# A smaller rotation table, plain first weights and a lane exchange on VectorE in an attention and expert kernel

## The chip, the cores and the metric

One Trainium2 chip; the program runs on all 8 of its NeuronCores, each with its own 4 of the 32 sequences, and no core talks to another. The time is that of the slowest core, in microseconds of the device.

## The reference

Two layers, each an attention with residual and a feed-forward part with residual, over x of shape (32, 128, 128) and a context of the same shape. The first layer, cut to what matters here:

```python
x = x + xattn0(layernorm(x), ctx, ctx)     # 16 heads of width 8
    q, k, v = xn @ Wq, ctx @ Wk, ctx @ Wv
    q, k = rope(q), rope(k)                # pairs (0,1), (2,3), ... of each head
        r1 = x1 * cos - x2 * sin           # x1 even lanes, x2 odd lanes
        r2 = x1 * sin + x2 * cos
    out = softmax(q @ k.T / sqrt(8)) @ v @ Wo
x = x + experts0(layernorm(x))             # 8 experts, the best 2 of them
x = x + xattn1(layernorm(x), ctx, ctx)     # window of 64, other rotation, biases
x = x + bitlinear_ffn(layernorm(x))        # ternary weights, 8-bit activations
```

The angles depend on the position and on the lane within a head (8 lanes), so a rotation table over 128 lanes repeats the same 8 rows 16 times.

## The kernel before

Everything is transposed: a tile has the 128 model lanes on the partitions and the 128 positions of one sequence along the free side. A unit u is one layer of one sequence (units 0 to 3 are layer 0, 4 to 7 layer 1). Each engine runs an instruction list that is written out by hand; the engines meet at semaphores, each list is strictly in order, and a wait holds up all that stands behind it. `BANKS` says by hand which of the 8 PSUM banks each product uses.

The inputs come in packs, one transfer each: SyncE issues a, c, d, f, g, i in this order, ScalarE b, q, e, j, h. Pack a holds x of sequence 0 and an identity, b the context of sequence 0 and the key weights (twice: plain, and with their columns swapped in pairs), c the rotation table and the head mask, q the query weights (twice), d sequence 1, e sequences 2 and 3 and the value weights, j the weights of layer 1.

Rotation before: `project_k` (L658) and `project_q` (L675) multiply by both copies of the weights, so that each unit has k and its partner-swapped k side by side; `rotate_k` (L1210) and `rotate_q` (L1231) multiply both by the cosine and the signed sine table, and `rotated_k` (L1219) and `rotated_q` (L1236) add the halves. `mask_keys_act` (L1010, ScalarE) writes four copies of the keys of units 0 and 1, each masked to one head in four; `mask_keys` (L485) does it on GpSimd for the others.

Unit 0 then goes: VectorE statistics of x (L1177, L1182), GpSimd 1/std (L464, L473), VectorE `normalise` (L1187), TensorE `turn_xn` (L623), ScalarE `xnT_out` (L994), `project_q(0)`, `rotate_q(0)`, `rotated_q(0)`, `scores(0)` (L725), `maxima(0, ...)` (L1242). `keep_warm` (L612) is n dummy matmuls of 512 columns on a constant tile; the list of TensorE begins with nine of them.

## Time and profile before

| | |
|---|---|
| time before, median of 3 runs | 110.98 us (110.73 to 112.61) |
| the profiled execution, its own time | 110.94 us |
| its span on the slowest core (core 2) | 108.8 us |
| spans of the eight cores | 107.9 to 108.8 us |
| TensorE busy on core 2 | 98.2 us (90%) |
| VectorE busy | 72.1 us (66%) |
| ScalarE busy | 60.1 us (55%) |
| GpSimd busy | 51.2 us (47%) |
| read from HBM | 5.04 MB |

The span runs from the first to the last instruction of a core; 2.14 us of the profiled execution's time lie outside it. Busy shares are means over stages with different limits, so what matters for a change at the head is who waits for whom there.

### The profile page before, as it was taken

To read this page: it belongs to the slowest core of one execution; us is meant where nothing else is said; L and a number is where in the kernel's file an instruction comes from. 1 tells how busy PE (TensorE), PEld (TensorE's weight loads), DVE (VectorE), ACT (ScalarE), POOL (GpSimd) and SP (SyncE) were. 2 spreads that over 40 slices of the span, in tenths; PEclk is the share of its full clock that TensorE was granted. 3 is DMA by queue.
4 is the path that set the end of the run, shared out by engine and by line. 5 is a ranking of instruction groups with operands and counts; after the bars stand their busy time and mean duration, and the time that the engine had idled before them with its cause. 6 is when DMAs were issued, how large, how long until landed. Compare 5 with 4: busy or idle time off the path is not lost.

```text
span 108.8 us, 2897 instructions; the slowest of 8 cores (107.9 to 108.8 us)
## 1 busy us (share of the span) xinstructions
PE 98.2 (90%) x1092; PEld 69.2 (64%) x1092; DVE 72.1 (66%) x245; ACT 60.1 (55%) x149; POOL 51.2 (47%) x101
## 2 busy tenths in 40 slices
PE   6999794989999999999999999999799899888860
PEld 2365662575777999989999959594446457431540
DVE  5328998866751605459563779998957408998850
ACT  5041627282599492263665834280586577799950
POOL 8602867008440373959750749903997007190000
PEclk9999999999999999999999999999999999999999
DMA  3998999400000000000000000000000000000012
GB/s 76 178 280 275 322 320 298 109 3 6 0 0 0 6 6 0 0 0 6 0 0 0 0 6 0 3 0 0 6 0 6 0 6 0 3 0 0 0 30 73
DMA packets 2606, 5.49 MB, mean 50 GB/s; under 512 B 288, under 2 KB 1824, under 8 KB 2336
## 3 DMA queue, kind: packets, MB, share of 16 engines
q1 hardware_dynamic: 1872, 2.88, 9.5%
q10 hardware_dynamic: 720, 2.43, 7.5%
q8 instruction: 9, 0.15, 0.5%
q14 instruction: 5, 0.04, 0.1%
HBM read 5.04 MB, written 0.26 MB: 49 GB/s over the span
## 4 chain that ended last, share of the span: by engine, by line
PE 49%; DVE 21%; issue 9%; POOL 9%; ACT 5%; DMA 4%; DVEq 0%; POOLq 0%; ACTq 0%
PE PS L876 12%; PE PS L891 11%; DVE nmax L1242 6%; PE PS L725 4%; PE PS L787 4%; DMA pack_b<-in_pack_b 4%; PE PS L757 3%; POOL Qmasked L496 3%; PE PS L658 2%; ACT P L1051 2%; PE PS L675 2%; DVE absmax L1428 2%; DVE stats L1177 1%; POOL fw1q L543 1%; PE PS L862 1%
## 5 line engine op out<-in xcount | busy, mean ns | idle before, releaser
L1242 DVE TENSOR_REDUCE nmax<-PS 128x8 f32<-128x1024 f32 x16 | 19.1, 1217 | 3.9 <-PE PS L725 3.8
L1092 ACT ACTIVATE hid<-PS,pack_f 128x128 f32<-128x128 f32 (+1 forms) x48 | 16.5, 404 | 8.6 <-PE PS L876 8.4
L1051 ACT ACTIVATE P<-PS 128x1024 f32<-128x1024 f32 x16 | 15.9, 1029 | 5.4 <-PE PS L768 5.4
L876 PE MATMUL PS<-xgT,pack_g 128*128 128x128 f32 (+1 forms) x96 | 16.8, 312 | 0.0
L891 PE MATMUL PS<-pack_h,hid 128*128 128x128 f32 x128 | 16.7, 276 | 0.0
L464 POOL TENSOR_SCALAR var_eps<-moments 128x1 f32<-128x1 f32 x16 | 3.6, 227 | 27.4 <-DVE moments L1182 27.2
L891 PEld LDWEIGHTS PS<-pack_h,hid 128*128 128x128 f32 x128 | 15.6, 192 | 0.2
L876 PEld LDWEIGHTS PS<-xgT,pack_g 128*128 128x128 f32 x96 | 13.8, 191 | 0.8
L725 PE MATMUL PS<-Kmasked,Q 32*128 32x512 f32 x64 | 9.1, 639 | 1.9 <-DVE nmax L1242 1.5
L473 POOL TENSOR_TENSOR rstd<-var_eps,minus_half 128x1 f32<-128x1 f32 x16 | 9.0, 568 | 0.6
L757 PE MATMUL PS<-Qmasked,K 32*128 32x512 f32 x64 | 9.0, 633 | 0.1
L496 POOL TENSOR_TENSOR Qmasked<-Q,pack_c 128x512 f32<-128x512 f32 x8 | 8.2, 1038 | 1.0 <-DVE Q L1236 1.0
L787 PE MATMUL PS<-P,V 128*32 128x128 f32 x256 | 8.4, 276 | 0.0
L994 ACT COPY xnT<-PS 128x128 f32<-128x128 f32 x8 | 2.1, 265 | 10.7 <-PE PS L623 10.6
L612 PE MATMUL PS<-warm 128*128 128x512 bf16 x16 | 6.5, 540 | 1.0 <-POOL warm L437 1.0
L787 PEld LDWEIGHTS PS<-P,V 128*32 128x32 f32 x256 | 6.4, 109 | 1.1 <-issue 0.3
L1349 DVE SCALAR_TENSOR_TENSOR pack_e<-PS,comb,pack_e 128x128 f32<-128x128 f32 x16 | 5.5, 346 | 2.1 <-PE PS L891 1.8
L485 POOL TENSOR_TENSOR Kmasked<-K,pack_c 128x512 f32<-128x512 f32 x6 | 6.2, 1038 | 0.4 <-DVE K L1219 0.4
L504 POOL TENSOR_TENSOR ktmp<-kbias,pack_j 128x512 f32<-128x512 f32 x2 | 2.5, 1271 | 6.5 <-ACT kbias L1018 6.5
L1349 DVE SCALAR_TENSOR_TENSOR pack_a<-PS,comb,pack_a 128x128 f32<-128x128 f32 x8 | 2.8, 345 | 4.1 <-PE PS L891 4.0
L768 PEld LDWEIGHTS PS<-mT,pick 32*128 32x128 bf16 x128 | 2.8, 93 | 4.3 <-issue 4.3
L1060 ACT COPY oT<-PS 128x256 f32<-128x256 f32 x8 | 3.0, 376 | 3.9 <-PE PS L787 3.9
(175 smaller groups left out, 192.9 us busy)
## 6 DMA issues: line engine op xcount, KB each, us to landing
pack_g<-in_pack_g SPq DMA_DIRECT2D x1, 1024.0 KB, 13.1
pack_h<-in_pack_h ACTq DMA_DIRECT2D x1, 1024.0 KB, 16.5
pack_j<-in_pack_j ACTq DMA_DIRECT2D x1, 706.5 KB, 12.6
pack_i<-in_pack_i SPq DMA_DIRECT2D x1, 512.0 KB, 16.6
pack_e<-in_pack_e ACTq DMA_DIRECT2D x1, 320.0 KB, 7.1
fb<-in_fb SPq DMA_DIRECT2D x1, 256.0 KB, 16.3
out_x<-yout SPq DMA_DIRECT2D x4, 64.0 KB, 2.2
pack_f<-in_pack_f SPq DMA_DIRECT2D x1, 212.0 KB, 7.1
```

The source lines that it names most:

```text
L473: pool.tensor_tensor(rstd[:, ln, s:s + 1], var_eps[:, ln, s:s + 1], minus_half[:, :], ALU.pow).then_inc(rstd_ready[ln], 1)
L496: pool.tensor_tensor(Q4[u % 4][:, :, :], Q[u][:, :].unsqueeze(1).broadcast_to([128, PER_ROW, 128]), hmask.unsqueeze(2).broadcast_to([128, ...
L612: pe.matmul(bank(*use)[:, 0:512], warm[:, :], warm[:, :].unsqueeze(1).broadcast_to([128, 4, 128]), start=True, stop=True)
L725: mm = pe.matmul(into[r], Q[u][row_group(r), :], K4[u][row_group(r), :, :], start=(L == 0), stop=True, skip_group_check=True)
L757: pe.matmul(into[r], K[L][row_group(r), s, :], Q4[u % 4][row_group(r), :, :], start=(L == 0), stop=False, skip_group_check=True)
L787: mm = pe.matmul(bank("o", u)[32 * i:32 * i + 32, 128 * p:128 * p + 128], V[L][:, s, first:first + 32], P[u % 4][:, h, :], start=(a == 0), ...
L876: mm = pe.matmul(bank("hid", g, e)[:, c * n * 128:(c + 1) * n * 128], w1[:, e, c * 128:(c + 1) * 128], xgT[g][:, :, :], start=True, stop=T ...
L891: mm = pe.matmul(bank("y", g, e)[:, b * 128:(b + 1) * 128], hid[expert(g, e) % HID_BUFFERS][:, c, b, :], w2[:, e, c, :], start=(c == 0), s ...
L1051: act.activation(P[u % 4][:, 8 * p:8 * p + 8, :], bank("turned", u, p).rearrange("p (h q) -> p h q", h=8), ACT.Exp).then_inc(exp_ready, 1)
L1092: act.activation(hid[expert(g, e) % HID_BUFFERS][:, c, 0:n, :], bank("hid", g, e)[:, c * n * 128:(c + 1) * n * 128].rearrange("p (b q) -> ...
L1242: dve.tensor_reduce(nmax[:, u, 8 * p:8 * p + 8], bank("max", u, p).rearrange("p (h k) -> p h k", h=8), AX.X, ALU.max, negate=True).then_in ...
L1349: dve.scalar_tensor_tensor(x, bank("y", g, e)[:, b * 128:(b + 1) * 128], comb[:, first + b, e:e + 1], x, ALU.mult, ALU.add).then_inc(m_y_a ...
```

## The change

Five things change, all at the head of the program.

- The rotation table of layer 0 is sent as 8 rows (`angles`, with an 8 x 128 matrix of ones and zeros, `spread`, in pack r). TensorE multiplies them (`spread_rope`), which repeats the 8 rows over 128 lanes, and ScalarE copies the result out of PSUM (`rope_out`). Head mask and `pick` move to pack a; pack c is gone.
- The packs b and q hold the plain weights alone. The swapped columns of both come in a pack s, behind q. Pack e is split: x of sequences 2 and 3 as e on SyncE's queue, their context and the value weights as v on ScalarE's.
- Unit 0 is projected once, not twice. `rotate_k(0)` and `rotate_q(0)` read the one product twice; the swap of neighbouring lanes is made behind it by VectorE (`partner_k`, `partner_q`: STREAM_SHUFFLE with the lane pattern p ^ 1), and `rotated_k(0)` and `rotated_q(0)` subtract. Units 1 to 3 still use swapped weights.
- The key masks of unit 0 are halved between ScalarE and GpSimd (`mask_half`).
- `keep_warm` at the head goes from nine matmuls to six before `spread_rope` and one behind it.

```diff
-    "a": (("x0", D), ("ident", 128)),
-    "b": (("ctx0", S), ("wk0", 2 * D)),
-    "c": (("rope0", 2 * 128), ("hmask", PER_ROW), ("pick", PER_ROW)),
-    "q": (("wq0", 2 * D),),
+    "a": (("x0", D), ("ident", 128), ("hmask", PER_ROW), ("pick", PER_ROW)),
+    "b": (("ctx0", S), ("wk0", D)),
+    "r": (("angles", 2 * 128), ("spread", 128)),
+    "q": (("wq0", D),),
     "d": (("x1", D), ("ctx1", S), ("identb", 64)),
-    "e": (("x2", D), ("x3", D), ("ctx2", S), ("ctx3", S), ("wv0", D)),
+    "s": (("wk0_partner", D), ("wq0_partner", D)),
+    "e": (("x2", D), ("x3", D)),
+    "v": (("ctx2", S), ("ctx3", S), ("wv0", D)),
...
-            for p in "acdfgi":
+            for p in "ardefgi":
...
+            def mask_half(u):
+
+                if unseen(pool, loaded["a"], 16):
+                    pool.wait_ge(loaded["a"], 16)
+                if unseen(pool, k_ready, u + 1):
+                    pool.wait_ge(k_ready, u + 1)
+                at, n = slice(HALF_ON_ACT, PER_ROW), PER_ROW - HALF_ON_ACT
+                pool.tensor_tensor(K4[u][:, at, :], K[0][:, u, :].unsqueeze(1).broadcast_to([128, n, 128]),
+                                   hmask[:, at].unsqueeze(2).broadcast_to([128, n, 128]), ALU.mult
+                                   ).then_inc(k4_half, 1)
...
-            inverse_std(0, 0); constants(4); norm_eps(0, 1); inverse_std(0, 1); norm_eps(0, 2); inverse_std(0, 2)
+            inverse_std(0, 0); constants(4); mask_half(0); norm_eps(0, 1); inverse_std(0, 1); norm_eps(0, 2); inverse_std(0, 2)
...
+            def spread_rope():
+                if unseen(pe, loaded["r"], 16):
+                    pe.wait_ge(loaded["r"], 16)
+                for used, times in held_before(("rope", 0)):
+                    if unseen(pe, used, times):
+                        pe.wait_ge(used, times)
+                pe.matmul(bank("rope", 0)[:, 0:256], spread, angles, start=True, stop=True).then_inc(rope_ps, 1)
+
...
-                        pe.wait_ge(loaded["e"], 16)
+                    if unseen(pe, loaded["v"], 16):
+                        pe.wait_ge(loaded["v"], 16)
+                if L == 0 and j:
+                    if unseen(pe, loaded["s"], 16):
+                        pe.wait_ge(loaded["s"], 16)
...
-                for i in range(2):
+                for i in range(2 if j else 1):
                     at = bank("k", j)[:, i * n * 128:(i + 1) * n * 128]
                     for b in range(n):
-                        mm = pe.matmul(at[:, b * 128:(b + 1) * 128], wk[L][:, i, :], ctxT[first + b], start=True,
+                        mm = pe.matmul(at[:, b * 128:(b + 1) * 128], wk[L][i], ctxT[first + b], start=True,
                                        stop=True, skip_group_check=True)
...
+                elif L == 0:
+                    if unseen(pe, loaded["s"], 16):
+                        pe.wait_ge(loaded["s"], 16)
...
-                    mm = pe.matmul(bank("q", u)[:, i * 128:(i + 1) * 128], wq[L][:, i, :], xnT[u % 2][:, :],
+                for i in range(2 if u else 1):
+                    mm = pe.matmul(bank("q", u)[:, i * 128:(i + 1) * 128], wq[L][i], xnT[u % 2][:, :],
                                    start=True, stop=True, skip_group_check=True)
                 mm.then_inc(q_ps, 1)
...
-            keep_warm(9, "xn", 0); project_k(0); keep_warm(1, "xn", 0); turn_xn(0); keep_warm(2, "q", 0); project_q(0)
+            keep_warm(6, "xn", 0); spread_rope(); keep_warm(1, "xn", 0); project_k(0); keep_warm(1, "xn", 0); turn_xn(0); keep_warm(2, "q", 0); project_q(0)
...
+            def rope_out():
+                if unseen(act, rope_ps, 1):
+                    act.wait_ge(rope_ps, 1)
+                act.copy(rope0[:, :, :], bank("rope", 0)[:, 0:256].rearrange("p (a t) -> p a t", a=2)
+                         ).then_inc(rope_ready, 1)
...
-                for i in range(PER_ROW):
+                for i in range(PER_ROW if u else HALF_ON_ACT):
...
-            first_table(); second_queue("bqejh"); xnT_out(0); mask_keys_act(0); xnT_out(1); mask_keys_act(1); xnT_out(2)
+            first_table(); second_queue("bqsvjh"); rope_out(); xnT_out(0); mask_keys_act(0); xnT_out(1); mask_keys_act(1); xnT_out(2)
...
-                if unseen(dve, loaded["cj"[L]], 16):
-                    dve.wait_ge(loaded["cj"[L]], 16)
+                if unseen(dve, rope_ready, 1):
+                    dve.wait_ge(rope_ready, 1)
+                if j == 0:
+                    dve.tensor_tensor(ktmp[j][:, :, :], bank("k", j)[:, 0:128].unsqueeze(1).broadcast_to([128, 2, 128]),
+                                      rope[L], ALU.mult).then_inc(k_turning, 1)
...
+            def partner_k():
+
+                if unseen(dve, k_turning, 1):
+                    dve.wait_ge(k_turning, 1)
+                dve.stream_shuffle(kbias[0][:, 0, :], ktmp[0][:, 1, :], PARTNER).then_inc(k_partner, 1)
...
                     dve.wait_ge(k_turning, j + 1)
+                if j == 0:
+                    if unseen(dve, k_partner, 1):
+                        dve.wait_ge(k_partner, 1)
+                    dve.tensor_tensor(K[L][:, 0, :], ktmp[j][:, 0, :], kbias[0][:, 0, :], ALU.subtract
+                                      ).then_inc(k_ready, 1)
...
+                if u == 0:
+                    both = bank("q", u)[:, 0:128].unsqueeze(1).broadcast_to([128, 2, 128])
...
+            def partner_q():
+
+                if unseen(dve, q_turning, 1):
+                    dve.wait_ge(q_turning, 1)
+                dve.stream_shuffle(qbias[0][:, 0, :], qtmp[0][:, 1, :], PARTNER).then_inc(q_partner, 1)
...
-            zero_values(); norm_stats(0, 0); norm_moments(0, 0); normalise(0); rotate_k(0); rotated_k(0)
-            rotate_q(0); norm_stats(0, 1); rotated_q(0); norm_moments(0, 1); rotate_k(1); rotated_k(1)
+            zero_values(); norm_stats(0, 0); norm_moments(0, 0); normalise(0); rotate_k(0); partner_k(); rotated_k(0)
+            rotate_q(0); norm_stats(0, 1); partner_q(); norm_moments(0, 1); rotated_q(0); rotate_k(1); rotated_k(1)
...
+    out["spread"] = (p[None, :] % DH == np.arange(DH)[:, None]).astype(np.float32)
...
-        "rope0": [consts["rope"][:, 0]], "rope1": [consts["rope"][:, 1]],
...
+        "angles": [consts["rope"][:DH, 0]], "rope1": [consts["rope"][:, 1]],
```

TensorE from its first instruction to the dummies ahead of the scores of unit 0; the names are the input packs, xn the normalised x and xnT its transpose. Before:

```order
L612 MATMUL PS<-warm 128x512 x9
L658 MATMUL PS<-pack_b 128x128 x2
L612 MATMUL PS<-warm 128x512
L623 MATMUL PS<-pack_a,xn 128x128
L612 MATMUL PS<-warm 128x512 x2
L675 MATMUL PS<-xnT,pack_q 128x128 x2
L612 MATMUL PS<-warm 128x512 x2
L658 MATMUL PS<-pack_d,pack_b 128x128 x2
L612 MATMUL PS<-warm 128x512 x2
```

and now:

```order
L638 MATMUL PS<-warm 128x512 x6
L657 MATMUL PS<-pack_r 128x256
L638 MATMUL PS<-warm 128x512
L695 MATMUL PS<-pack_b 128x128
L638 MATMUL PS<-warm 128x512
L649 MATMUL PS<-pack_a,xn 128x128
L638 MATMUL PS<-warm 128x512 x2
L715 MATMUL PS<-xnT,pack_q 128x128
L638 MATMUL PS<-warm 128x512 x2
L695 MATMUL PS<-pack_d,pack_b 128x128
L695 MATMUL PS<-pack_d,pack_s 128x128
L638 MATMUL PS<-warm 128x512 x2
```

The spreading product and one dummy stand where three dummies stood, the projections of unit 0 are one matmul each, and the projection of keys 1 reads pack s.

VectorE from the rotation of keys 0 to the first maxima (nmax); ktmp and qtmp are the products with the table. Before:

```order
L1210 TENSOR_TENSOR ktmp<-PS,pack_c 128x256
L1219 TENSOR_TENSOR K<-ktmp 128x128
L1231 TENSOR_TENSOR qtmp<-PS,pack_c 128x256
L1177 BN_STATS stats<-pack_d 128x6
L1236 TENSOR_TENSOR Q<-qtmp 128x128
L1182 BN_AGGR moments<-stats 128x2
L1210 TENSOR_TENSOR ktmp<-PS,pack_c 128x256
L1219 TENSOR_TENSOR K<-ktmp 128x128
L1187 TENSOR_SCALAR xn<-pack_d,moments,rstd 128x128
L1177 BN_STATS stats<-pack_e 128x6
L1182 BN_AGGR moments<-stats 128x2
L1242 TENSOR_REDUCE nmax<-PS 128x8
```

and now, down to the normalised x of sequence 1:

```order
L1260 TENSOR_TENSOR ktmp<-PS,rope 128x256
L1272 STREAM_SHUFFLE kbias<-ktmp 128x128
L1281 TENSOR_TENSOR K<-ktmp,kbias 128x128
L1300 TENSOR_TENSOR qtmp<-PS,rope 128x256
L1226 BN_STATS stats<-pack_d 128x6
L1306 STREAM_SHUFFLE qbias<-qtmp 128x128
L1231 BN_AGGR moments<-stats 128x2
L1314 TENSOR_TENSOR Q<-qtmp,qbias 128x128
L1263 TENSOR_TENSOR ktmp<-PS,rope 128x256
L1284 TENSOR_TENSOR K<-ktmp 128x128
L1236 TENSOR_SCALAR xn<-pack_d,moments,rstd 128x128
```

One STREAM_SHUFFLE stands behind each of the two products of unit 0, and the sum that makes Q has moved behind the moments of sequence 1.

ScalarE's transfers, its queue's first rows, before:

```order
L979 DMA pack_b<-in_pack_b 128x384
L979 DMA pack_q<-in_pack_q 128x256
L979 DMA pack_e<-in_pack_e 128x640
L979 DMA pack_j<-in_pack_j 128x1413
L979 DMA pack_h<-in_pack_h 128x2048
```

and now, with the copy of the table behind them:

```order
L1022 DMA pack_b<-in_pack_b 128x256
L1022 DMA pack_q<-in_pack_q 128x128
L1022 DMA pack_s<-in_pack_s 128x256
L1022 DMA pack_v<-in_pack_v 128x384
L1022 DMA pack_j<-in_pack_j 128x1413
L1022 DMA pack_h<-in_pack_h 128x2048
L1035 COPY rope<-PS 128x256
```

Pack s has come in between q and the rest, and the table's copy stands ahead of the first transpose's.

## Rows read from the trace of the kernel before

**Rows 1.** The page: busy tenths in 40 slices; one group of part 5.

```profile
DVE  5328998866751605459563779998957408998850
...
DMA  3998999400000000000000000000000000000012
...
L485 POOL TENSOR_TENSOR Kmasked<-K,pack_c 128x512 f32<-128x512 f32 x6 | 6.2, 1038 | 0.4 <-DVE K L1219 0.4
```

**Rows 2.** The slowest core: span and mean granted clock.

```profile
core 2: 108.8 us, clock 1.000
```

**Rows 3.** The chain that ended last, core 2, its head: start, us, what.

```profile
5.12 1.22 PE PS L658 x4
6.35 0.43 PE PS L612
6.77 0.21 PE PS L623
6.99 0.43 PE PS L612 x2
...
7.43 0.70 PE PS L675 x4
...
8.15 0.42 DVE qtmp L1231
...
10.81 1.02 DVE nmax L1242
```

**Rows 4.** Transfers of core 2: out<-in, issuing queue, KB, us from issue to landing.

```profile
pack_e<-in_pack_e ACTq DMA_DIRECT2D x1, 320.0 KB, 7.1
...
pack_b<-in_pack_b ACTq DMA_DIRECT2D x1, 192.0 KB, 4.0
pack_d<-in_pack_d SPq DMA_DIRECT2D x1, 160.0 KB, 5.6
pack_c<-in_pack_c SPq DMA_DIRECT2D x1, 132.0 KB, 4.4
pack_a<-in_pack_a SPq DMA_DIRECT2D x1, 128.0 KB, 2.1
pack_q<-in_pack_q ACTq DMA_DIRECT2D x1, 128.0 KB, 5.5
```

**Rows 5.** Timeline of core 5, TensorE and VectorE: start, us, instructions [idle before, releaser].

```profile
0.98 3.58 PE L612 MATMUL PS<-warm 128*128 128x512 bf16 x9 [0.98 <-POOL warm L437]
...
4.62 0.34 DVE L1187 TENSOR_SCALAR xn<-pack_a,moments,rstd 128x128 f32<-128x128 f32 x1 [1.00 <-POOL rstd L473]
...
5.35 0.71 PE L658 MATMUL PS<-pack_b 128*128 128x128 f32 x4 [0.78 <-DMA pack_b<-in_pack_b]
...
7.40 0.71 PE L675 MATMUL PS<-xnT,pack_q 128*128 128x128 f32 x4 [0.59 <-DMA pack_q<-in_pack_q]
```

**Rows 6.** Timeline of core 6, TensorE and VectorE.

```profile
5.89 0.30 PE L623 MATMUL PS<-pack_a,xn 128*128 128x128 f32 x1 [0.52 <-DVE xn L1187]
...
6.64 0.68 PE L675 MATMUL PS<-xnT,pack_q 128*128 128x128 f32 x4
...
10.09 0.29 DVE L1177 BATCH_NORM_STATS2 stats<-pack_e 128x6 f32<-128x128 f32 x1 [0.49 <-DMA pack_e<-in_pack_e]
```

**Rows 7.** Groups by line, core 2, 0.9 to 5.1 us: busy us, mean ns.

```profile
L612 PE MATMUL PS<-warm 128*128 128x512 bf16 x9 | 4.0, 631 | 1.0 <-POOL warm L437 1.0
```

**Rows 8.** Groups by line and form, core 2, 0 to 11 us.

```profile
L1010 ACT ACTIVATE Kmasked<-K,pack_c 128x128 f32<-128x128 f32 x5 | 1.7, 395 | 0.0
...
L1219 DVE TENSOR_TENSOR K<-ktmp 128x128 f32<-128x128 f32 x2 | 0.6, 292 | 0.1
...
L1187 DVE TENSOR_SCALAR xn<-pack_d,moments,rstd 128x128 f32<-128x128 f32 x1 | 0.3, 345 | 0.3 <-POOL rstd L473 0.3
```

**Rows 9.** Timeline of core 2, TensorE, the first scores.

```profile
9.35 1.14 PE L725 MATMUL PS<-Kmasked,Q 32*128 32x512 f32 x8
```

**Rows 10.** Busy time by stretch, core 2: us; PE, PEld, DVE, ACT, POOL; clock, DMA share, GB/s.

```profile
11.00:18.00 7.00, 5.01 (x57) 3.56 (x55) 7.00 (x15) 3.48 (x10) 5.60 (x9) 1.00 0.98 315
```

More of the change, by code:

```diff
@@ L48 @@
 KEYS_ON_ACT = (0, 1)
+HALF_ON_ACT = PER_ROW // 2
+PARTNER = [lane ^ 1 for lane in range(32)]
 B2_AFTER = 1
@@ L113, in sem @@
             return ctx.enter_context(nc.semaphore(name))
[L116 removed]
+        packs = {p: sb(f"pack_{p}", [ROWS_OF.get(p, 128), sum(n for _, n in parts)]) for p, parts in PACKS.items()}
         def packed(name):
```

63 lines of the change are left out of this document (42 added, 21 removed).

## Prediction

> **What bounds the kernel now.** I read the cores first, then the chain of waits, then the transfers, then the timelines of the head, core by core.
>
> Core 2 is the slowest [rows 2], and its chain starts with the landing of pack b: issued at 1.1 us, 4.0 us on the way [rows 4], so TensorE's first real product starts at 5.12. From there to the first maxima (nmax) the chain runs through everything that the change touches: keys 0, a dummy, the turn of x, two dummies, queries 0, the rotation on VectorE, GpSimd's 1/std of sequence 1, nmax [rows 3]. From 11 to 18 us VectorE is busy for 7.00 of 7.00 us [rows 10], and the page shows it nearly full up to 19 us [rows 1]. So whatever makes VectorE's rotation of queries 0 start earlier moves nmax, and all that follows, by the same amount, as long as the transfers keep up; behind 22 us none can be waited for, since the DMA engines are idle from there [rows 1]. The question is what makes queries 0 start at about 7.4 us, and the cores differ in this:
>
> - Core 2: TensorE. The nine dummies took 4.0 us, 0.43 us from one to the next, with a mean duration of 631 ns [rows 7]; the two dummies at 6.99 took 0.43 us together [rows 3]. The column of the granted clock says 1.000 for the core [rows 2], but the matmuls show its lower level (1.2 GHz) up to about 7 us and the higher (2.4 GHz) behind it. Keys 0, four matmul passes, took 1.22 us at the lower level [rows 3], and 0.71 at the higher one on core 5 [rows 5].
> - Core 5: the transfers. Nine dummies in 3.58 us, so the rise came at about 4 us; then TensorE stood idle for pack b (0.78 us) and pack q (0.59 us) [rows 5]. Queries 0 started at 7.40 too.
> - Core 6: pack a. The turn of x waited for xn (0.52 us), and queries 0 started at 6.64, the earliest of the eight [rows 6]. The other five lie between these.
>
> **The change part by part.**
>
> *Loads.* On SyncE's queue c (132 KB) gives way to r (8 rows, 12 KB), a grows by 4 KB. On ScalarE's, b shrinks from 192 to 128 KB and q from 128 to 64 KB. Ahead of q's end ScalarE's queue carried 320 KB and lands them at 7.0 us on core 2; now 192 KB, which was the point of b's end, 5.1 us [rows 4]. So q lands between 5.1 and 7.0, and I take 5.6, near the lower end, since the queue has as many bytes ahead and SyncE's fewer. Pack s ends where q ended, at 320 KB, so 7.0 at the latest. Pack e (now x of sequences 2 and 3) ends at 432 KB of SyncE's queue, where d ended at 420 KB at 7.2 us [rows 4]; v ends at 512 KB of ScalarE's, between q's 7.0 and e's 9.1. Pack r stands right behind a: between a's landing, 2.8 us, and c's, 5.6 [rows 4]; I take 3.5, as only 8 rows are behind a.
> The Trainium skill speaks against this part (DMA: Bandwidth & Descriptors, Rules for kernel authors): many small transfers should be coalesced, and under 64 KB mostly overhead is paid. By that rule q, halved to 64 KB in as many rows, lands hardly earlier, which is the second rival below.
>
> *TensorE at the head, lower clock (core 2).* The dummies end at 0.98 + 6 x 0.43 = 3.54. The spreading product has 256 columns in f32, as many as the two products of keys 0 together, with one load of weights for their two: at most their 1.22 us, at least one of them, 0.61 [rows 3]; I take 1.0, nearer to the same number of columns. Then a dummy 0.43, keys 0 as one product 0.61, a dummy 0.43, the turn 0.42 [rows 3]: 6.43. Two dummies, the second at the higher clock, 0.43 + 0.21: 7.07. Before it was 7.43, so 0.36 us are gained, since half of keys 0 and three dummies go, and the product, a dummy and the end of the wait for b come. Queries 0 as one product takes 0.35 instead of 0.70 [rows 3]. Gain at the rotation: 0.36 + 0.35 = 0.71.
> If the clock rises later still than on core 2, which another execution may show, all is at the lower level: before 5.12 + 1.22 + 0.43 + 0.42 + 0.86 = 8.05 and queries 1.22; now 6.43 + 0.86 = 7.29 and queries 0.61. Gain 0.76 + 0.61 = 1.37.
>
> *TensorE, higher clock early (core 5).* The bound is then xn, 4.62 + 0.34 [rows 5], the turn, the copy and the start: core 6 went from xn's wait to queries 0 in 0.75 us [rows 6], so 5.8. With q landed at 5.6 the gain is 1.6 + 0.35 = 1.95 there. Core 6 itself gains 0.35 only.
>
> *VectorE.* Between the rotation of queries 0 and nmax the order gets one STREAM_SHUFFLE more. No row of before shows one. Bounds: nothing, if it only fills the 0.3 us in which VectorE waits for 1/std ahead of xn [rows 8]; 0.6 us, if it costs two f32 passes of 292 ns like the sum of the halves [rows 8] and the whole of the rest is late. The sum for Q has been moved behind the moments, so that only the shuffle, against that sum, stands in the way of GpSimd's start; I take 0.1 us of delay. The Trainium skill lists STREAM_SHUFFLE in f32 at one element a cycle, about 2400 ns for 2048 (VectorE: DVE Perf Modes, The perf-mode tier table); an estimate by that is 150 ns and a fixed part here, which would leave the sum as it is. The shuffle for the keys, 0.3 us, comes before queries 0 are there; its cover is their projection, and without it it would cost its 0.3.
> Net at nmax: 0.71 - 0.1 = 0.6 on core 2, up to 1.37 - 0.1 = 1.3 in an all-low head, 1.85 on core 5, 0.25 on core 6.
>
> *What is hidden.* ScalarE's copy of the table (128x256, some 0.4 us) runs at about 4.6 to 5.0, before keys 0 are out; ScalarE's list has only the turn's copy behind it, which comes at 6.4. The key masks of unit 0: ScalarE's five took 1.7 us with the first four for unit 0, now two, 0.6 us [rows 8]; GpSimd's half is half of 1038 ns [rows 1], done about 0.6 us after the keys, long before GpSimd gets the moments of sequence 1, which is queued behind it. Two more issues on ScalarE's queue and one on SyncE's put j, h, f, g, i back by some 0.5 us each; nothing waits for them. The second half of keys 1 waits for s: at 7.0 plus 0.61 that is 7.6 at the latest, when VectorE asks for it at about queries' start + 1.6, 8.6 on core 2. The first scores started at 9.35 and took 1.1 us [rows 9]; they keep their distance of 1.9 us from queries 0, and their first half is out at + 2.5, ahead of nmax at + 3.1.
>
> **Sum.** The slowest core counts, and it is the one where the clock rises last: 0.6 to 1.3, and I take 0.9. That makes the span 107.9 and the execution 110.94 - 0.9 = 110.04; the median before lies 0.04 above the profiled execution, so 110.1 us. The cores with an early clock gain more and stop being near the slowest.
>
> **The rivals.**
>
> *All cores gain fully.* If the spreading product is near 0.6 and q is early, even the late cores gain 1.3, and others 1.85: 109.1 to 109.6. For it speaks that on core 5 both waits at the head are for transfers that shrink [rows 5]; against it, that on core 2 neither is. 0.17.
>
> *The loads don't come earlier.* b and q keep 128 rows each, and it may be the rows and not the bytes that take the time. Then q lands at 7.0 as now, and s, as the third of ScalarE's queue, between 7.0 and e's 9.1. At 8.5 keys 1 come at 9.1, just when VectorE turned them before; nothing is gained: 110.9 to 111.0. This is what the rule of the Trainium skill above would come to. For it speaks that c, with fewer bytes than b and an issue at the same time, landed later [rows 4]. Against it, that a, also 128 rows, needed 2.1 us in all and q 5.5 [rows 4]: what q waited for was what stood ahead of it, and that shrinks by c's rows too. 0.14.
>
> *Slower: a hole at TensorE's head keeps its clock down.* Six dummies end at 3.54 us, and `spread_rope` waits for r in front of everything. Nine dummies lasted until 5.0 us and needed no transfer [rows 7]. If r lands a microsecond later than that on one core, TensorE stands idle just before the clock would rise, and if the rise is missed until the first scores are through, the part from queries 0 to the scores' end doubles from 3.0 us to 5.9. VectorE covers 0.6 of that, and 0.7 are gained elsewhere: 1.6 to 2.3 us slower, 112.5 to 113.3. It decides from where r lands: below 4 us it can't happen. It speaks against it that core 5 stood idle for 0.78 us behind its rise and kept the higher level [rows 5]. 0.09.
>
> **How the numbers follow.** The forecast has 0.60: 109.5 to 110.5 alone. With the full gain below and no gain above, the range is 109.1 to 111.1; what is left out is the slow case and the deepest gain. 2% of the time before is 2.2 us, about what a measurement of this kernel can tell from no change. Faster by more than that needs more than core 5's 1.85 on every core: 0.07. Slower by over 2% is a part of the last rival: 0.05. The rest is 0.88.
>
> **What would show it.** Right: one TensorE matmul group of pack r at 3.5 to 4.6; queries 0 at 5.8 to 7.1 on all cores and nowhere a wait for pack q; the shuffle at 0.2 to 0.3 us; nmax 0.3 to 1.9 earlier with the slowest core moved least; VectorE full behind it. Wrong: a wait for q or s ahead of a projection, keys 1 turned after 9 us, an idle stretch of over 0.5 us ahead of the product of r, dummies at 0.43 us each behind 8 us, or a new wait between 11 and 35 us that eats a gain which nmax had.

## The result, and the profile after

The changed kernel takes 112.34 us (median of 5 runs, 112.15 to 113.09), the kernel before 110.93 in the same comparison: ratio 1.0158, 95% interval 1.012 to 1.0196. It is slower, by 1.6%; 110.1 was forecast, with 111.1 as the upper end. Ratios and mean spans below leave out runs in which one die was disturbed or that took over 1.5% longer than the fastest of the same kernel (two of four in e3, five of ten in f4, seven of thirteen in h2); medians are over all runs.

The cores of the changed kernel's profiled execution (112.34 us, of which 110.6 are the slowest core's span), against 107.9 to 108.8 us before, all eight:

```profile
core 0: 110.6 us, clock 0.988
...
core 2: 107.2 us, clock 0.997
...
core 7: 106.7 us, clock 1.000
```

Two cores gained 1.6 us, six lost 0.8 to 2.3. So the change does what it promised on two cores, and the question is what differs on the others. The chain that ended last, core 0, its head (start, us, what), answers to [rows 3]:

```profile
3.72 1.15 PE PS L657 x2
4.87 0.54 PE PS L638
...
7.33 0.43 PE PS L715 x2
7.76 0.85 PE PS L638 x2
8.61 0.65 PE PS L695 x4
9.26 0.43 PE PS L638 x2
9.69 1.08 PE PS L768 x8
...
10.80 0.95 DVE nmax L1323
...
12.22 1.11 DVE xn L1236
13.34 1.13 DVE nmax L1323
```

L657 is the spreading product, L638 the dummies, L715 queries 0, L695 the keys, L768 the scores. The pair of dummies behind queries 0 takes 0.85 us, and the next pair 0.43: TensorE's clock is at its lower level (1.2 GHz) until about 8.9 us. The timeline of the same core, TensorE (start, us, instruction [idle before]), shows it plainer, since two dummies in one group read 1.06 us at the lower level and 0.59 at the higher:

```profile
3.65 0.50 PEld L657 LDWEIGHTS PS<-pack_r 8*128 8x128 f32 x2 [0.84 <-DMA pack_r<-in_pack_r]
3.65 1.22 PE L657 MATMUL PS<-pack_r 8*128 8x256 f32 x2
...
7.55 1.06 PE L638 MATMUL PS<-warm 128*128 128x512 bf16 x2
...
9.10 0.59 PE L638 MATMUL PS<-warm 128*128 128x512 bf16 x2
```

On this core and on cores 4 and 6, the product starts at 3.65 us, as soon as the six dummies are through; the other three late cores waited 0.2 to 0.4 us for r. Core 7, the fastest, where the clock rose during the spreading product:

```profile
3.98 0.85 PE L657 MATMUL PS<-pack_r 8*128 8x256 f32 x2 [0.26 <-DMA pack_r<-in_pack_r]
...
5.53 0.59 PE L638 MATMUL PS<-warm 128*128 128x512 bf16 x2
6.14 0.46 PE L715 MATMUL PS<-xnT,pack_q 128*128 128x128 f32 x2
6.44 0.59 PE L638 MATMUL PS<-warm 128*128 128x512 bf16 x2
```

On six cores the pair behind queries 0 reads 1.04 or 1.06 us, on cores 2 and 7 0.59. Before, and in a second profile of that kernel (experiment e1), it reads 0.59 on all sixteen cores: the rise came at 4 to 7 us everywhere. Core 0 before (that pair, queries 0 rotated, the first nmax, xn of sequence 2):

```profile
7.58 0.59 PE L612 MATMUL PS<-warm 128*128 128x512 bf16 x2
...
7.79 0.42 DVE L1231 TENSOR_TENSOR qtmp<-PS,pack_c 128x256 f32<-128x256 f32 x1 [1.07 <-PE PS L675]
...
10.36 1.19 DVE L1242 TENSOR_REDUCE nmax<-PS 128x8 f32<-128x1024 f32 x1
...
11.67 0.38 DVE L1187 TENSOR_SCALAR xn<-pack_e,moments,rstd 128x128 f32<-128x128 f32 x1
```

That is the first finding. The second is in the row of xn in the chain, 1.11 us; in the chain of before the same piece took 0.29. VectorE and GpSimd on core 0 now:

```profile
7.79 0.42 DVE L1300 TENSOR_TENSOR qtmp<-PS,rope 128x256 f32<-128x256 f32 x1 [0.83 <-PE PS L715]
...
10.54 0.18 DVE L1231 BATCH_NORM_AGGREGATE moments<-stats 128x2 f32<-128x6 f32 x1
...
10.80 1.22 DVE L1323 TENSOR_REDUCE nmax<-PS 128x8 f32<-128x1024 f32 x1
...
12.14 1.20 DVE L1236 TENSOR_SCALAR xn<-pack_e,moments,rstd 128x128 f32<-128x128 f32 x1
12.21 1.04 POOL L522 TENSOR_TENSOR Qmasked<-Q,pack_a 128x512 f32<-128x512 f32 x1
```

and on core 7, where the same instruction takes 0.38 us:

```profile
9.15 0.18 DVE L1231 BATCH_NORM_AGGREGATE moments<-stats 128x2 f32<-128x6 f32 x1
9.25 1.19 DVE L1323 TENSOR_REDUCE nmax<-PS 128x8 f32<-128x1024 f32 x1
...
10.55 0.38 DVE L1236 TENSOR_SCALAR xn<-pack_e,moments,rstd 128x128 f32<-128x128 f32 x1
10.81 1.04 POOL L522 TENSOR_TENSOR Qmasked<-Q,pack_a 128x512 f32<-128x512 f32 x1
```

The xn of sequence 2 on core 0 ends 0.09 us behind GpSimd's masks: it stood still while they ran. GpSimd's work hangs on the moments, xn on the end of nmax. Where the scores are late, nmax starts 0.26 us or more behind the moments' start instead of 0.10. On cores 0 and 5 xn then slips from 0.26 us ahead of the masks to 0.07, and on cores 1, 3, 4 and 6 it starts 0.2 to 0.35 us behind them; on all six it ends 0.08 or 0.09 us behind their end. These six, the cores with the late rise, have 0.77 to 1.20 us here, the two others 0.38. The Trainium skill (SBUF — State Buffer, Who interferes with whom) says that a VectorE tensor_scalar in a two-port mode and a GpSimd instruction exclude each other for a whole instruction. The rows agree as to the exclusion, with 1.20 us for 0.38, though no row shows the mode. Which of the two waits is not told by the starts in the profile: 0.07 us ahead of the masks xn is the one that waits, 0.26 us ahead it is not.

The transfers of core 2 answer to [rows 4] (KB, us from issue to landing; q was issued at 1.5 us, s at 2.0):

```profile
pack_b<-in_pack_b ACTq DMA_DIRECT2D x1, 128.0 KB, 2.2
...
pack_s<-in_pack_s ACTq DMA_DIRECT2D x1, 128.0 KB, 5.3
pack_q<-in_pack_q ACTq DMA_DIRECT2D x1, 64.0 KB, 5.0
```

Pack b came 1.8 us sooner, q half a microsecond (5.0 for 5.5), s at 7.3. Core 2 is not typical: in the means of the eight cores b went from 3.5 to 2.5 us and q from 5.4 to 4.7, and a second profile of the kernel before has 5.0 for q. From the second nmax to the end of the span a core needs 95.85 to 95.95 us in the changed kernel, except core 0 (97.3), and 95.9 to 96.5 before. So all that the change does is done by the second nmax: 13.26 to 13.92 us on the six late cores, 10.85 and 11.34 on cores 7 and 2, against 11.83 to 12.34 before. VectorE is full behind it (core 0), as in [rows 10]:

```profile
11.00:18.00 7.00, 5.25 (x59) 3.80 (x57) 7.00 (x15) 2.73 (x9) 4.59 (x8) 1.00 0.96 316
```

### The profile page after: what moved, and what is told of

Its sections match the earlier page's. It is cut to its first block, busy times and chain, and to the rows that moved or that the text cites. A ratio compares the mean times of both kernels' runs of the same rounds, so it can differ in the third digit from the quotient of the medians.

```text
span 110.6 us, 2897 instructions; the slowest of 8 cores (106.7 to 110.6 us)
## 1 busy us (share of the span) xinstructions
PE 98.5 (89%) x1088; PEld 69.5 (63%) x1088; DVE 73.6 (67%) x249; ACT 59.8 (54%) x148; POOL 51.8 (47%) x102
## 4 chain that ended last, share of the span: by engine, by line
PE 54%; DVE 20%; issue 9%; POOL 8%; ACT 4%; DVEq 0%; POOLq 0%; ACTq 0%
PE PS L919 12%; PE PS L934 11%; DVE nmax L1323 6%; PE PS L638 5%; PE PS L768 5%; PE PS L830 4%; PE PS L800 3%; POOL Qmasked L522 3%; PE PS L695 2%; ACT P L1100 2%; DVE absmax L1509 2%; PE PS L715 1%; POOL fw1q L569 1%; PE PS L905 1%; POOL fw2q L569 1%
## 5 line engine op out<-in xcount | busy, mean ns | idle before, releaser
L768 PE MATMUL PS<-Kmasked,Q 32*128 32x512 f32 x64 | 9.1, 639 | 1.9 <-DVE nmax L1323 1.5
L522 POOL TENSOR_TENSOR Qmasked<-Q,pack_a 128x512 f32<-128x512 f32 x8 | 8.2, 1040 | 2.0 <-DVE Q L1317 2.0
L638 PE MATMUL PS<-warm 128*128 128x512 bf16 x14 | 6.7, 594 | 1.0 <-POOL warm L452 1.0
L500 POOL TENSOR_TENSOR Kmasked<-K,pack_a 128x512 f32<-128x512 f32 x6 | 6.2, 1039 | 0.4 <-DVE K L1284 0.4
```

Of the source, the lines that this page charges most:

```text
L522: pool.tensor_tensor(Q4[u % 4][:, :, :], Q[u][:, :].unsqueeze(1).broadcast_to([128, PER_ROW, 128]), hmask.unsqueeze(2).broadcast_to([128, ...
L638: pe.matmul(bank(*use)[:, 0:512], warm[:, :], warm[:, :].unsqueeze(1).broadcast_to([128, 4, 128]), start=True, stop=True)
L768: mm = pe.matmul(into[r], Q[u][row_group(r), :], K4[u][row_group(r), :, :], start=(L == 0), stop=True, skip_group_check=True)
```

## The experiments

Two theories were set against each other for the late rise. **Rows:** the spreading product works 8 of the array's 128 rows for 1.22 us, and such a stretch keeps the clock from rising much as an idle one would, although TensorE is busy. **Hole:** the idle stretch ahead of it, until r lands, does it. For each run I give how many of the profile's eight cores have the pair of dummies behind queries 0 above 0.62 us (late), how many xn of sequence 2 above 0.6 us (collided), and the mean span over all cores and runs, beside that of the kernel before in the same comparison. The counts come from one execution each. The mean span is the steadiest number here, since the slowest of eight cores also carries chance near the end (core 0 above). For the changed kernel itself the three are 6, 6 and 108.98 us; the kernel before has 108.07 in the comparison of the first four runs. So the cores lose 0.9 us on average, where the time lost 1.4.

**e1_before_again.** No edit.

> The kernel before, unchanged, for a second profile of it. If the late rise of TensorE's clock in the changed kernel belongs to the change, this profile shows the rise at 4 to 7.5 us on all eight cores, nmax from 10.2 to 10.8 us and no stretched xn; ratio 1.00. If it was chance, some cores here rise at 8.7 to 10.5 us too.

Ratio 0.9991 (0.9946 to 1.0036); 0 late, 0 collided; mean span 107.95 against 108.07 us. The early rise of before was no chance.

**e2_seven_dummies.** On the changed kernel:

```diff
-keep_warm(6, "xn", 0); spread_rope(); keep_warm(1, "xn", 0); project_k(0)
+keep_warm(7, "xn", 0); spread_rope(); keep_warm(1, "xn", 0); project_k(0)
```

> The changed kernel with seven dummies instead of six ahead of the spreading product, which closes the idle stretch of 0.1 to 0.6 us in front of it. Theory hole (TensorE's idle stretch before the product keeps the clock down): the rise comes at 4 to 7.5 us on nearly all cores, the first nmax falls from 10.8..11.7 to about 9.5..10.2 us, the ratio to before is 0.98 to 0.995. Theory rows (the product itself, with 8 of 128 rows, is what keeps it down): rise still at 8.7 to 10.5 us on most cores, first nmax up to 12 us, ratio 1.015 to 1.02.

112.6 us, ratio 1.0191 (1.0163 to 1.0219); 3 late, 3 collided; mean span 108.92 against 108.07. The product starts within 0.1 us of the dummies' end and three cores are still late, so the hole is not the whole cause; it is neither the outcome expected of the hole nor that of the rows, which was most cores. On the five early cores the clock rose before the product was through. Cores 1 and 2 collided with an early clock, as keys 1 waited 0.7 and 0.6 us for s.

**e3_full_rows.** As e2, and the tile of r is cleared by GpSimd on 128 rows, its eight rows loaded on top, and the product done on 128 rows:

```diff
-ROWS_OF.get(p, 128)
+128
+pool.memset(packs["r"][:, :], 0.0).then_inc(r_zeroed, 1)
```

> As the run with seven dummies, but the tile of pack r is zeroed over all 128 rows first, and the spreading product uses 128 rows instead of 8 (same result, same columns, same place). Theory rows: the rise comes at 4 to 7.5 us again, first nmax at 9.4 to 10.2 us, no stretched xn, ratio 0.98 to 0.995. Theory hole: like the run with seven dummies, whatever that shows. r lands about 0.3 us later here, since its transfer waits for the zeroing.

Median 112.41 us of four runs, the lower two 111.12 and 111.39, too few for a ratio; mean span 107.69 against 108.07. By the pair of dummies 0 cores are late, and 1 collided. Seven cores rise by 7 us; the eighth, core 3, waited 1.0 us for r and rose only during queries 0, at about 8.6, without a collision. The one that collided is core 1, with an early clock: its keys 1 waited 0.5 us for s. The same product with 120 rows of zeros added leaves the clock's rise early: for the rows.

**e4_mask_after_xn.** The changed kernel, with GpSimd's first query masks behind xn of sequence 2:

```diff
+if u == 0 and unseen(pool, xn_ready, 3):
+    pool.wait_ge(xn_ready, 3)
```

> The changed kernel, but GpSimd's masked queries of unit 0 wait until VectorE has written xn of sequence 2. Theory collision (VectorE's xn of sequence 2 takes 0.8 to 1.2 us instead of 0.38 because GpSimd's masking runs beside it): xn is back at 0.35 to 0.4 us on all cores, the second nmax comes 0.4 to 0.8 us earlier on the late cores, ratio 1.005 to 1.012 instead of 1.016. Rival: xn is long for another reason (it waits for its inputs), then nothing moves.

112.02 us, ratio 1.0101 (1.0036 to 1.0166); 7 late, none collided; mean span 108.27 against 108.07. Core 0 of it:

```profile
11.89 0.33 DVE L1238 TENSOR_SCALAR xn<-pack_e,moments,rstd 128x128 f32<-128x128 f32 x1
...
12.36 1.04 POOL L524 TENSOR_TENSOR Qmasked<-Q,pack_a 128x512 f32<-128x512 f32 x1 [0.36 <-DVE xn L1238]
```

The collision is a cause of its own: the mean span falls by 0.7 us from 108.98, and the ratio from 1.0158 to 1.0101, though the two intervals overlap. The wait of the masks costs nothing that shows. It leaves the clock as late as it was.

**f1_before_8row_product and f2_before_128row_product.** The kernel *before*, with three dummies replaced by one product that nobody reads, on 8 and on 128 rows:

```diff
-keep_warm(9, "xn", 0); project_k(0)
+keep_warm(6, "xn", 0); extra_product(); keep_warm(1, "xn", 0); project_k(0)
+pe.matmul(bank("xn", 0)[:, 0:256], onesq[0:8, :], onesq[0:8, :].unsqueeze(1).broadcast_to([8, 2, 128]), ...)
```

> The kernel before, with nothing of the change: only, among TensorE's nine first dummies, three are replaced by one float32 product of 8 rows on 256 columns of ones and one dummy (six dummies, product, one dummy), so that the row is busy throughout and ends where it did. Nobody reads the product. If a product with 8 rows at this place keeps TensorE's clock down (theory rows), the rise must now come late, from 8 us on, on most cores, as in the changed kernel (6 of 8), against none of 16 core profiles of the kernel before; the second sweep of maxima then starts at 12.5 us or later and the time is 111.3 to 112.3 us. If the idle hole behind the dummies or the late loads did it (theory hole), the rise stays at 4 to 7 us on all cores and the time at 110.5 to 111.0 us.

> The twin of the run with 8 rows: the same place, the same 256 columns and float32, on 128 rows. Theory rows: the clock rises at 4 to 7 us on all eight cores and the time is that of before, 110.5 to 111.0 us. If it is not the rows but the form of the product (float32 in place of the dummies' bfloat16) that keeps the clock down, it is as late here as in the twin, and the time is 111.3 us or more.

With 8 rows 113.54 us, ratio 1.0259 (1.0198 to 1.032), 6 late, 4 collided, mean span 109.30 against 107.95. With 128 rows ratio 1.0061 (1.0015 to 1.0107), none late, none collided, mean span 107.79. (Its ratio is not in the spans: what lies around the slowest core's span was 3 us or more in six of its ten runs, and 2.1 or 2.2 in those of before. The same holds for two of the four runs with 8 rows, so there too the mean span is the better measure, 1.35 us more.) The time with 8 rows, 113.54 us, lies above the 111.3 to 112.3 expected, and that with 128 rows, 111.47, above the 110.5 to 111.0. So the loss is made in the kernel before, with nothing of the change in it, and on five of the six late cores with no wait for a transfer ahead of keys 0. On the two early ones the clock rose while the product ran. That is so throughout: of the 32 cores in the profiles of the changed kernel, e2, e4 and f1, the clock had risen on ten when the 8-row product was through (the next dummy reads 0.39 us), and these are early; on the other 22 it had not (0.61 us), and all of them are late. Core 2 of the two, 8 rows first:

```profile
3.65 1.22 PE L628 MATMUL PS<-onesq 8*128 8x256 f32 x2
...
7.55 1.06 PE L681 MATMUL PS<-xnT,pack_q 128*128 128x128 f32 x4
8.40 1.06 PE L612 MATMUL PS<-warm 128*128 128x512 bf16 x2
...
12.90 1.20 DVE L1193 TENSOR_SCALAR xn<-pack_e,moments,rstd 128x128 f32<-128x128 f32 x1
```

```profile
3.51 1.06 PE L628 MATMUL PS<-onesq 128*128 128x256 f32 x2
...
7.05 0.61 PE L681 MATMUL PS<-xnT,pack_q 128*128 128x128 f32 x4
7.49 0.59 PE L612 MATMUL PS<-warm 128*128 128x512 bf16 x2
```

TensorE's column of busy time is full in both, but queries 0 take 1.06 us in the one and 0.61 in the other. One difference besides the rows: with 8 the next instruction comes 1.15 us behind the product's start, with 128 only 0.86, since its weights are not loaded behind the dummy before it (their load starts with the product, at 3.65 us; that of the 128 rows at 3.09, ahead of 3.51). The last three experiments are about that inner gap.

**f3_full_rows_mask_after.** e3 and e4 together.

> The changed kernel with seven dummies ahead of the spreading product, that product on 128 rows (120 of them zeros), and GpSimd's masks of the first queries held back until VectorE's xn of sequence 2 has been written. Theory rows with theory collision: the clock rises by 7 us on at least six cores, xn of sequence 2 takes 0.33 to 0.38 us on all cores, and the time is 109.8 to 110.7 us, at or below the kernel before. If neither was the cause of the loss, it stays at 112 us. A core whose row of the table lands at 5 us or later can still rise late, which would keep the slowest core at 111 us.

Ratio 1.0014 (0.9969 to 1.0059); 2 late, none collided; mean span 107.71 against 107.95. The loss is gone, but the gain that was expected (109.8 to 110.7 us) is not there: median 111.32. The two late cores are those that waited longest for r (0.5 and 0.6 us), as the clearing holds its issue back.

**f4_bf16_thirds.** The table as three bfloat16 parts under one another, 24 rows, one pass; six dummies, product, two dummies; with e4's wait:

```diff
-"r": (("angles", 2 * 128), ("spread", 128)),   # 8 rows, float32
+"r": (("angles", 128), ("spread", 64)),        # 24 rows, bfloat16 in pairs
```

> The changed kernel with the rotation table packed as three bfloat16 parts on 24 rows (their sum is the float32 table): the spreading product is then one pass of bfloat16 instead of a float32 one, estimated at a quarter of its 1.22 us, 0.2 to 0.4 us, and takes half the bytes. Six dummies, product, two dummies; the masks of the first queries behind xn of sequence 2 as in the run with that change. Theory rows (what counts is the time that TensorE spends on few rows): the rise comes at 4 to 7 us on most cores, queries 0 turn 0.5 to 1 us earlier, and the time is 109.3 to 110.5 us. Theory hole: the rise is as late as in the changed kernel on most cores, and the time is about 111.5 to 112 us.

Ratio 0.9994 (0.9945 to 1.0043); 2 late; mean span 107.42 against 107.95, the lowest of all. The median is 111.56 us, above the 109.3 to 110.5 expected, and over all ten runs the mean span is 107.58. The product reads 0.39 us, and the row after it starts 0.32 us later. Core 3, one of the two late ones, had the longest wait for r:

```profile
4.31 0.39 PE L659 MATMUL PS<-pack_r 24*128 24x256 bf16 x1 [0.59 <-DMA pack_r<-in_pack_r]
...
7.38 0.63 PE L717 MATMUL PS<-xnT,pack_q 128*128 128x128 f32 x2
```

**g1_thirds_behind_eight.** f4 with eight dummies ahead of the product and none behind.

> The run with the three bfloat16 parts again (one pass of 0.39 us on 24 rows, masks of the first queries behind xn of sequence 2), with eight dummies ahead of the spreading product in place of six, and none between it and keys 0: the dummies end at about 4.6 us, behind the landing of the table's rows (3.65 to 4.31 us there), so TensorE has no hole ahead of keys 0. Theory that few rows and idle holes both keep the clock down: it rises at 4 to 7 us on all eight cores (6 of 8 in the run with six dummies, where the two late cores waited 0.4 and 0.6 us), xn of sequence 2 is at 10.3 to 11.2 us, and the time is 109.5 to 110.3 us, 0.5 to 1% under the kernel before. Theory that few rows alone do it and holes do nothing: as in the run with six dummies, two cores of eight late, and the time is 110.5 to 111 us.

Ratio 0.9989 (0.9939 to 1.0039); 0 late, 0 collided; mean span 107.85 against 108.29. The clock is as expected, the time is not (median 111.36 us, 109.5 to 110.3 expected): xn of sequence 2 is at 11.0 to 12.5 us, not 10.3 to 11.2, because q (on core 1 at 7.8 us) and s (keys 1 at 7.5 to 8.9) are now what TensorE waits for. In this execution the same packs also landed later than in f4, q by 0.8 us and s by 0.8 in the mean of the cores.

**g2_no_product.** The changed kernel with the whole table loaded, 128 rows, and no spreading product; nine dummies.

> The changed kernel with one part undone: the whole rotation table (128 rows of 256 columns) is loaded from memory in place of its eight rows, TensorE spreads nothing and ScalarE copies nothing; nine dummies ahead of keys 0 as before. The smaller loads of first weights, the single products of keys 0 and queries 0, the lane exchange and the split of the first key masks stay. Theory rows: the clock rises at 4 to 7 us on all cores, and what the rest of the change is worth shows: queries 0 turn at 6.6 to 7.3 us in place of 7.4 to 8.2, and the time is 109.7 to 110.5 us. Theory that the rest of the change (the loads, the exchange, the earlier masks) made the loss: 111.5 us or more. It can also be that the table of 131 KB lands too late for keys 0's rotation, which would leave it at 110.7 to 111 us.

Ratio 1.0042 (0.9986 to 1.0099), median 111.9 us where 109.7 to 110.5 was expected; 1 late (it waited 2.05 us for b), but 7 collided; mean span 108.76 against 108.29. I had missed this: without the product the rest of the change is still no gain. Core 6, clock early:

```profile
7.88 0.46 PE L685 MATMUL PS<-pack_d,pack_b 128*128 128x128 f32 x2 [0.30 <-DMA pack_s<-in_pack_s]
...
9.85 0.18 DVE L1215 BATCH_NORM_AGGREGATE moments<-stats 128x2 f32<-128x6 f32 x1
...
10.10 1.23 DVE L1307 TENSOR_REDUCE nmax<-PS 128x8 f32<-128x1024 f32 x1
...
11.44 1.20 DVE L1220 TENSOR_SCALAR xn<-pack_e,moments,rstd 128x128 f32<-128x128 f32 x1
11.52 1.04 POOL L520 TENSOR_TENSOR Qmasked<-Q,pack_a 128x512 f32<-128x512 f32 x1
```

Keys 1 wait for the partner weights, the scores queued behind them are late, nmax starts 0.25 us behind the moments, and xn meets the masks. So the later block of swapped weights makes the collision too, with no clock in it. Core 2, the only one without a collision, is also the only early one that did not wait for s.

**g3_before_seven_dummies.** The kernel before, with seven dummies for nine:

```diff
-keep_warm(9, "xn", 0); project_k(0)
+keep_warm(7, "xn", 0); project_k(0)
```

> The kernel before with seven dummies in place of nine ahead of keys 0, nothing else: the dummies end at 4.15 us, and the keys' weights land at 4.6 to 5.3 us, so TensorE idles 0.4 to 1.2 us, and no product with few rows is in the row. Theory hole (an idle stretch of half a microsecond there is enough by itself): the clock rises late, from 8 us on, on several cores, and the time is 111.3 to 112.3 us. Theory rows alone: the rise comes at 4 to 7 us as before and the time is 110.5 to 111 us.

Ratio 1.0099 (1.0036 to 1.0163); 2 late, 1 collided; mean span 108.65 against 108.29. A hole is enough by itself. Core 3, late:

```profile
5.43 1.23 PE L658 MATMUL PS<-pack_b 128*128 128x128 f32 x4 [1.28 <-DMA pack_b<-in_pack_b]
...
7.94 1.06 PE L675 MATMUL PS<-xnT,pack_q 128*128 128x128 f32 x4
```

But core 0 waited as long (1.3 us) and rose early, and core 6 was late after a wait of 0.5 us. On which core a given hole does harm is not told by its length alone; that stays open.

**h1_no_product_mask_after.** g2 with e4's wait.

> The run with no spreading product (the whole table loaded from memory) with one thing more: GpSimd masks the first queries only behind VectorE's xn of sequence 2. In that run xn of sequence 2 took 1.20 us on six of eight cores while the masks ran. Theory collision: it now takes 0.33 to 0.38 us on all cores, the second sweep of maxima starts 0.6 to 0.9 us earlier (11.4 to 12.5 us), and the mean span of the cores falls from 108.8 to 108.0 to 108.3 us, the time to 110.9 to 111.3 us. Theory that the partner weights' load costs it all: the mean span stays at 108.7 us or more.

Ratio 0.9982 (0.9934 to 1.003); 0 late, 0 collided; mean span 107.91 against 108.41, where g2 was 0.47 above. The collision was worth all of that, close to 1 us in the mean span between the two comparisons.

**h2_thirds_large_loads_held.** f4 with seven dummies, product, one dummy, and the blocks g, h, i and j issued by SyncE once s has landed:

```diff
-for p in "ardefgi":
+for p in "ardefjghi":
+    if p == "j":
+        sp.wait_ge(loaded["s"], 16)
```

> The version with the three bfloat16 parts (seven dummies, product, one dummy, masks behind xn of sequence 2), with the loads that are needed only after 20 us (the megabyte blocks g, h, i and j) issued by SyncE behind the landing of the partner weights s. Theory contention: s lands at 6 to 7 us in place of 7.5 to 8.9 us, keys 1 follows queries 0 and its dummies without a wait, the second sweep of maxima starts at 10.6 to 11.2 us on most cores, the mean core span is 107.0 to 107.4 us and the time 109.5 to 110.2 us, 0.5 to 1% under the kernel before. Theory that the landing is bound by something else than the loads behind it: s lands as before, mean core span 107.5 to 107.9 us. It can also cost: block j is wanted at 21.8 us and g later, and their landing moves by some 4 us.

Ratio 0.9936 (0.9879 to 0.9994); 0 late, 0 collided; mean span 107.59 against 108.41. Keys 1 start at 7.0 to 7.9 us (7.5 to 8.9 in g1) and the second nmax at 11.0 to 11.9. It is the one version whose whole interval lies below 1, though barely; the median, 111.52 us against 111.65, hardly moves and misses the 109.5 to 110.2 expected. That holding the large blocks back makes s land sooner is not shown: s took 5.3 us from issue to landing in the mean of the cores, 6.0 in g1, but 5.2 in f4, which holds nothing back.

**i1_before_64row_product, i2_before_32row_product, i3_before_8row_dummies.** As f1, with 64 and with 32 rows; and with the last three of the nine dummies on 8 rows instead of the product:

```diff
-keep_warm(9, "xn", 0); project_k(0)
+keep_warm(6, "xn", 0); thin_dummies(); project_k(0)
+for _ in range(3):
+    pe.matmul(bank("xn", 0)[:, 0:512], warm[0:8, :], warm[0:8, :].unsqueeze(1).broadcast_to([8, 4, 128]), ...)
```

> The kernel before, with three dummies replaced by one unread float32 product of 256 columns on 64 rows. In the run with 8 rows TensorE's next instruction came 1.15 us behind the product's start, in that with 128 rows 0.86 us, as the product's weight load was exposed with 8 rows and hidden with 128. If 64 rows also read 1.15 us (exposed load), the two theories part: theory rows (few rows count as little activity) puts this run between the two, with 0 to 3 late cores and a time of 111 to 112.5 us; theory gap (the 0.3 us of exposed load keeps the clock down) has 5 or more late cores, as with 8 rows, and 113 us or more.

> The same on 32 rows. Theory rows: near the run with 8 rows, 3 to 6 late cores, a time of 112 to 113.5 us, and not fewer late cores than with 64 rows. Theory gap: the same count as with 64 rows and with 8, if the stretch to TensorE's next instruction reads 1.15 us in all three.

> The kernel before, with the last three of the nine first dummies on 8 rows instead of 128: the same bfloat16, the same 512 columns, the same 0.43 us from one to the next but for at most 0.1 us of exposed load at each. Theory rows: 1.3 us of little activity in the same place, so at least 5 cores are late and the time is 112.8 us or more, as with the 8-row product. Theory gap: the gaps are a third of those or less, so at most 2 cores are late and the time is 110.5 to 111.7 us.

The exposed load is the same with 8, 32 and 64 rows where the clock stays low, 1.15 us to the next row. What follows is not:

| in the row of dummies | late cores | collided | ratio (interval) | mean span, against before |
|---|---|---|---|---|
| 8 rows, float32 (f1) | 6 | 4 | 1.0259 (1.0198 to 1.032) | 109.30, 107.95 |
| 32 rows (i2) | 3 | 1 | 1.0115 (1.0002 to 1.0229) | 108.92, 108.40 |
| 64 rows (i1) | 2 | 2 | 1.0043 (0.9982 to 1.0104) | 108.37, 108.40 |
| 128 rows (f2) | 0 | 0 | 1.0061 (1.0015 to 1.0107) | 107.79, 107.95 |
| three dummies on 8 rows (i3) | 7 | 4 | 1.0122 (1.0078 to 1.0167) | 109.75, 108.40 |

The harm falls as the rows rise, with the gap unchanged from 8 to 64 rows: 1.35, 0.5 and 0.0 us in the mean span. (What lies around the span is 3 us or more in four of the ten runs with 64 rows and one of the four with 32, as with 128, so the ratios say less.) Plain thin dummies, whose gaps add up to 0.24 us (keys 0 start at 5.04, on cores 1 and 4 of before at 4.80) against 0.4 with the 8-row product, do as much as that product, 1.35 us. So it is the rows; the gap alone, with 64 rows, costs nothing that shows. Core 0 of i3, where no row shows TensorE idle ahead of keys 0:

```profile
3.66 1.46 PE L627 MATMUL PS<-warm 8*128 8x512 bf16 x3
5.04 1.22 PE L663 MATMUL PS<-pack_b 128*128 128x128 f32 x4
...
8.41 1.06 PE L612 MATMUL PS<-warm 128*128 128x512 bf16 x2
```

## Why the prediction was wrong, step by step

- *The loads.* Pack b came sooner than said, 3.3 us; r's product started at 3.65 us where r was there in time and at 3.95 to 4.12 where it was not (3.5 taken). Pack q was the miss: 5.6 taken, 6.5 measured on core 2, 7.0 before. Half the bytes saved 0.5 us there. For q the rival *The loads don't come earlier* was nearer; for b, with the same 128 rows and 1.8 us sooner, it was wrong. The rule that it named (the Trainium skill, DMA: Bandwidth & Descriptors, Rules for kernel authors: under 64 KB mostly overhead is paid) goes with the 5.0 us of q's 64 KB, after 5.5 for 128 KB. The sign *nowhere a wait for pack q* failed on core 2, whose queries 0 waited 0.74 us. Pack s was bounded at 7.0 us; it landed at 6.7 to 7.8 us on the eight cores and, in g1, at up to 8.8. I had priced a late s only at VectorE's rotation of keys 1, and not at the scores queued behind keys 1 on TensorE.
- *TensorE at the head.* The product took 1.22 us, the upper bound, and 1.15 to the next instruction, not 1.0. The turn was put at 0.42 with [rows 3], which show 0.21 to the next instruction (core 0 now: 0.21 too), and keys 0 as one product took 0.43, not 0.61. These errors come to 7.12 for the start of queries 0 at the lower level, where 7.29 was said. **The step that failed** is the one behind it: "the second at the higher clock, 0.43 + 0.21". The sum put the product in the place of three dummies and kept the clock's rise at 7 us; on six cores the pair of dummies behind queries 0 still ran at the lower level, at 7.6 us and later. f1 shows that just this exchange moves the rise behind 8 us on most cores, and f2 with i1, i2 and i3 that the 8 rows do it.
- *All at the lower level.* My bound for that, a gain of 1.37 us at the rotation, was right on one side: it has queries 0 done at 7.90, and with the rise at 8.9 us core 0 rotates them at 7.79. But it set this against a kernel before that is also all low, at 9.27, which none of sixteen cores shows: core 0 before has 7.79 too, and core 2 8.15. And the bound stopped at the rotation. Behind it a pair of dummies and most of keys 1 also run at the lower level, and the first nmax comes at 10.80, 10.36 on that core before.
- *VectorE.* The shuffle took 0.29 us, inside the bounds; it is hidden, since on core 7 the first nmax starts 2.61 us behind the rotation, and 2.57 before. *What is hidden* missed the collision: I checked that GpSimd's key masks were done in time, not what its first query masks meet on VectorE when the distance between the two shifts by 0.2 us.
- *The slow rival* had the right victim, a rise of the clock that is missed, and the wrong trigger: an idle hole, which below 4 us for r "can't happen". On cores 0, 4 and 6 the product started at 3.65 us and it happened, by the rows. Its time, 112.5 to 113.3, was near the 112.34 measured, but by another road. Its 0.09 was too low, and holes do matter (g3), at half a microsecond and not only at one.
- *What would show it* listed the sign that came true: dummies at 0.43 us each behind 8 us.

The account of the loss: on the six late cores the first nmax comes 0.2 to 1.35 us later than on the same cores before, and the second 1.0 to 2.0 us later. The first goes with the late clock; the 0.4 to 0.9 us between the two are the collision. By e4 the collision is 0.7 of the 0.9 us lost in the mean span, and what is left, 0.2 us, is the clock's own part less what the smaller blocks gain. f3 and f4, which repair clock and collision, return to before's time, and lie 0.2 and 0.5 us below it in the mean span. That the rest of the gain is spent on waiting for q and s is read from their rows (0.3 to 0.9 us ahead of keys 1), and not shown by a run. Core 0's additional 1.4 us behind 90 us (clock 0.87 in its last 10 us) is in no theory here, and its cause stays open; such a dip near the end is also in core 4 of f1.

## What to carry to other kernels

Filler work that keeps TensorE's clock up must fill the array's rows as well as its time: a product on 8 rows in its midst delayed the rise on every core whose clock had not risen by its end; shorten it (one bfloat16 pass instead of float32), fill its rows, or put it where no rise is due. When a load is cut into a first and a later block, follow who is queued behind the later one on every engine. When a change moves one engine against another by tenths of a microsecond, look at which VectorE and GpSimd instructions now overlap.

## What the runs showed of the hardware

- A float32 product of 8, 32 or 64 rows keeps TensorE for 1.15 us at the lower level, one of 128 rows for 0.86, as its weights are loaded behind the instruction before it (f1, i2, i1, f2). In one profile of each, with 8, 32, 64 and 128 rows, the clock rises late behind it on 6, 3, 2 and 0 of 8 cores.
- With three dummies on 8 rows the clock of core 5 rose, and fell again some microseconds later: a pair of dummies in 0.59 us at 6.28, and the next pair in 1.06 at 8.10 (i3); TensorE had waited 0.9 us for b ahead of the first pair and waited 0.2 us for q between the two.
- A 24-row product in bfloat16 for 0.39 us, in the same place, leaves the rise early on 6 of 8 cores, and the two others had idle holes of 0.4 and 0.6 us ahead of it (f4); behind eight dummies it is early on 8 (g1).
- VectorE's tensor_scalar on 128x128 float32, 0.33 us alone and 0.38 beside the end of GpSimd's 128x512 copy of `pick` (cores 3 and 2 of f4), takes 1.20 us when GpSimd's 128x512 product (1.04 us) starts within 0.1 us of it, although its own row starts first. A reduction from PSUM takes 1.21 us beside that product (core 7 of the changed kernel) and 1.22 without it (core 0).
- Transfers, second in ScalarE's queue: 64 KB needed 4.7 us where 128 KB had needed 5.4, in the mean of the eight cores; two executions of the kernel before differ by 0.4 us in that mean (5.4 and 5.0), and g1 and f4, with the same packs, by 0.8.
